# A fused adapter and FP8 layer on eight cores: eight weight maxima moved to the last chunk, one half of the sums of squares moved behind the next chunk's first screening

**Profiler page.** One profiled execution on the slowest core, in us unless ns is written; L12 is line 12 of the kernel. 1 busy time (PEld: TensorE's weight loads), 2 busy tenths in 40 slices (PEclk: granted clock), 3 DMA queues, 4 the chain that ended last, 5 costly groups with the idle time before them and its releaser, 6 DMA issues.

```text
span 233.3 us, 2614 instructions; the slowest of 8 cores (229.4 to 233.3 us)
## 1 busy us (share of the span) xinstructions
PE 213.4 (91%) x999; PEld 130.3 (56%) x999; DVE 143.0 (61%) x214; ACT 105.1 (45%) x101; POOL 51.7 (22%) x28
## 2 busy tenths in 40 slices
PE   0469999999989999999989999999999999798994
PEld 0338887545434444444434434478788788574443
DVE  0057726828783853857887998773345155389782
ACT  2367582486692591791570549120300220087610
POOL 0389994001051430430400000000002001006000
PEclk9999999999999999999999999999999999999999
DMA  5899999119999673073083000000000202139995
GB/s 73 278 307 352 338 324 267 71 6 276 278 308 317 259 210 152 0 209 151 3 209 151 0 0 3 0 0 0 3 0 0 90 1 64 49 110 300 209 292 175
DMA packets 10962, 34.04 MB, mean 146 GB/s; under 512 B 1600, under 2 KB 2112, under 8 KB 10944
## 3 DMA queue, kind: packets, MB, share of 16 engines
q1 hardware_dynamic: 9504, 30.48, 41.1%
q0 software_dynamic: 864, 3.21, 6.3%
q10 hardware_dynamic: 576, 0.11, 0.5%
HBM read 31.70 MB, written 2.10 MB: 145 GB/s over the span
## 4 chain that ended last, share of the span: by engine, by line
PE 71%; DVE 18%; DMA 5%; issue 3%; ACT 1%; SPq 1%; DVEq 0%
PE h_ps L472 28%; PE h_ps L474 10%; PE h_ps L571 7%; PE h_ps L492 6%; DMA w_land<-in_W 5%; PE h_ps L703 4%; DVE tok_max L945 3%; PE side L451 2%; DVE weight_maxima L986 2%; DVE weight_q L1199 2%; PE h_ps L639 2%; PE h_ps L503 2%; PE side L456 2%; DVE h_own L1185 2%; DVE sq_sum L951 1%
## 5 line engine op out<-in xcount | busy, mean ns | idle before, releaser
L472 PE MATMUL h_ps<-w,x 128*128 128x512 f16 x384 | 87.0, 380 | 0.3 <-DVE tok_max L945 0.3
L472 PEld LDWEIGHTS h_ps<-w,x 128*128 128x128 f16 x384 | 36.2, 98 | 46.3 <-issue 4.4
L945 DVE TENSOR_REDUCE tok_max<-h_ps 128x1 f32<-128x1024 f32 x29 | 35.3, 1223 | 31.9 <-PE h_ps L492 31.7
L474 PE MATMUL h_ps<-w_hi,x_hi 128*128 128x512 f32 x112 | 30.5, 421 | 11.2 <-ACT w_hi L768 8.9
L745 ACT ACTIVATE sq<-x 128x2048 bf16<-128x2048 f16 x12 | 22.9, 1905 | 31.9 <-DVE sq_sum L951 31.9
L474 PEld LDWEIGHTS h_ps<-w_hi,x_hi 128*128 128x128 f32 x112 | 22.2, 202 | 16.8 <-issue 11.8
L737 ACT ACTIVATE x<-x_land 128x1024 f16<-128x1024 f32 x24 | 23.7, 1045 | 8.3 <-issue 6.5
L397 POOL TENSOR_TENSOR w_sq_sum<-w_sq_sum,w_sq 128x1152 bf16<-128x1152 bf16 x7 | 17.2, 2458 | 42.6 <-ACT w_sq L751 42.6
L385 POOL TENSOR_SCALAR w<-w_land 128x1024 f16<-128x1024 f32 x8 | 24.1, 3025 | 9.8 <-DMA w_land<-in_W 9.8
L492 PE MATMUL h_ps<-b_hi,xa_hi 128*128 128x512 f32 x62 | 22.9, 459 | 1.9 <-DVE xa_hi L917 1.9
L402 POOL DMA_INDIRECT cand_x<-in_x_rows,cand_row x1 | 1.2, 1219 | 63.9 <-DVE cand_row L1048 63.9
(11 more groups left out here) (181 smaller groups left out, 252.6 us busy)
## 6 DMA issues: line engine op xcount, KB each, us to landing
x_land<-in_x_t SPq DMA_DIRECT2D x31, 512.0 KB, 6.6
weight_f<-in_weight SPq DMA_DIRECT2D x8, 512.0 KB, 14.4
w_land<-in_W SPq DMA_DIRECT2D x7, 512.0 KB, 14.5
res<-in_bias SPq DMA_DIRECT2D x4, 512.0 KB, 6.8
res<-in_x_rows POOLq DMA_DIRECT2D x4, 512.0 KB, 9.2
out<-res SPq DMA_DIRECT2D x7, 256.0 KB, 3.3
x_land<-in_x_t SPq DMA_DIRECT2D x2, 256.0 KB, 7.8
w_land<-in_W SPq DMA_DIRECT2D x2, 256.0 KB, 7.4
```

The lines of the kernel that those rows point to most:

```text
L472: nc.tensor.matmul(ps[:, hs], x_16[:, c % 2, k, tok(j)], w_16[:, k, hs], start=k == 0, stop=False)
L474: nc.tensor.matmul(ps[:, hs], x_hi[:, k, tok(j)], w_hi[:, k, hs], start=k == 0, stop=False)
L945: nc.vector.tensor_reduce(tok_max[:, n:n + 1], h, AX.X, ALU.max, apply_absolute_value=True).then_inc(screened, 1)
```

**Old kernel.**

| what | us |
|---|---|
| time, median of 3 runs (234.83 to 235.41) | 234.99 |
| span of the profiled execution, slowest core (1) | 233.3 |
| spans of the 8 cores | 229.4 to 233.3 |
| TensorE busy / VectorE busy | 213.4 / 143.0 |
| VectorE: one maximum of 128x1024 weights (L986) | 1.22 |
| VectorE: from its start to that of the instruction behind it | 1.25 |
| TensorE, chunk start without a wait (from 80.34): adapter product, first block, adapter term | 1.74, 3.45, 0.47 |
| TensorE, each further sequence: block, adapter term | 3.47, 0.47 |
| VectorE: screening of (7, 0) starts | 167.26 |
| indirect DMA of the candidate's row, issue to landing | 4.3 |
| TensorE: first transpose of the candidate's rows starts (L579) | 184.12 |

**Task.**

```python
# x: (32, 128, 1024), W and weight: (1024, 1024), A: (8, 16, 1024), Bm: (8, 1024, 16)
H = jnp.einsum('btd,od->bto', x, W)
xa = jnp.einsum('btd,brd->btr', x, A[adapter_idx])
h = H + jnp.einsum('btr,bor->bto', xa, Bm[adapter_idx]) * scalings[adapter_idx][:, None, None]
amax_x = jnp.max(jnp.abs(h))            # over all 32 sequences
amax_w = jnp.max(jnp.abs(weight))
x_scale = amax_x / (448.0 * 0.8)
w_scale = jnp.maximum(amax_x, amax_w) / (448.0 * 0.8)
out = x + einsum('bsd,od->bso', fp8(h / x_scale) * x_scale, fp8(weight / w_scale) * w_scale) + bias
```

**Patch.** The eight maxima of the weight rows stood one each behind the screenings of chunks 4 and 5; they now stand behind the first three screenings of chunk 7, three, three and two. The sums of the second half of chunk 1's squares stood behind the last screening of chunk 1; they now stand behind the first screening of chunk 2.

```diff
-SUMS |= {(0, 3): (0, 0), (1, 0): (0, 1), (1, 2): (1, 0), (1, 3): (1, 1)}
+SUMS |= {(0, 3): (0, 0), (1, 0): (0, 1), (1, 2): (1, 0), (2, 0): (1, 1)}
...
-BETWEEN = {(4 + k // 4, k % 4): (f"weight_max {k}",) for k in range(KT)}
+BETWEEN = {(OWN, j): tuple(f"weight_max {k}" for k in range(3 * j, min(3 * j + 3, KT))) for j in range(3)}
```

**Estimate beforehand.** TensorE was taken to bound the kernel where the change acts, waiting only for VectorE's late masks. A gain of 2.6 us against a cost of 4.0 us made it net 1.4 us slower: 236.3 us, range 235.0 to 237.3.

**Effect.** Run time went up by 1.3%.

The changed kernel takes 237.86 us (median of 4 runs, 237.45 to 238.46) against 235.20 us of the kernel before in its 4 runs; the ratio is 1.0128, 95% interval 1.0099 to 1.0157, or 3.0 us slower (0.0128 x 235.2). The forecast was 236.3 us with a range up to 237.3: the direction was right, the size was not.

The account below looks back on a forecast made before the run.

Parts of the forecast that it names:

- The gain at the chunk starts: Starts of chunks 2, 5 and 6: adapter terms no longer late, 1.1, 0.9 and 0.6 us back, together 2.6 us.
- The last screening 4.6 us late, TensorE idle for 3.6 us: Chunk 7: 4.6 us of 10.0 us of maxima do not fit; TensorE stalls 3.6 us at the mask's transpose.
- The cost of that delay: Chunk 7, candidate's row and mask come later against TensorE: cost 4.0 us, net 1.4 us slower.
- 0.5 us of slack: Candidate row's transfer after the last screening: lands at 183.65 against its use at about 184.1, 0.5 us left.
- What follows gives nothing back: After the candidate row's use: a chain of dependent steps on three engines, which recovers none of the delay.
- The way to a faster kernel: Slow sums vanish, other cores gain more, candidate's path loses only 2.6 us: 234.8 us; faster by over 0.3%: 0.08.

Follow-up runs that it names:

- the sums alone: Against the kernel before, only the sums of squares moved, behind the first screening of chunk 2; the weight maxima stayed in chunks 4 and 5; ratio 0.9944.
- the maxima alone: Against the kernel before, only the eight weight maxima moved, from chunks 4 and 5 to chunk 7; 238.60 us, ratio 1.0180.

**Why the prediction had the direction and not the size.**

The main cause of the outcome: eight weight maxima of 1.25 us, 10.0 us in all, were put into a stretch of chunk 7 where VectorE had 5.3 us of idle time. The last screening came 4.6 us late, and with it the row of the candidate sequence and its mask, for which TensorE idled 3.6 us; behind that idle time it worked at half its clock for a while on 7 of 8 cores. In the traces the stretch from the first correction product to the first transpose of the candidate's rows grew from 7.41 to 12.84 us (medians of 8 cores), 5.43 us; the relief of chunks 2, 5 and 6 gave 2.71 us back. With the maxima moved alone the kernel took 1.018 of the time before; with four of the eight kept in chunks 4 and 5, so that the rest fitted, the stretch was 7.40 us and the kernel took 0.990 of the time before, 231.9 us. That pair shows the cause.

Point by point:

- **The gain at the chunk starts, where TensorE no longer waits for VectorE's mask, forecast 2.6 us: right.** Measured 2.71 us (median of 8 cores; within 0.05 us the same on each). Taken apart, the sums alone gave 1.14 (forecast 1.1) and the maxima alone 1.56 (forecast 0.9 + 0.6). All of it reached the end: the sums alone made the ratio 0.9944.
- **The last screening 4.6 us late, TensorE idle for 3.6 us: right in size, one reading off.** Against the first correction product the screening starts 4.58 us later, and the idle time measured 3.63 or 3.64 us on all eight cores. The mask's transpose itself came 3.80 us later (4.08 to 7.88 us behind that product): in the kernel before, the mask was ready 0.83 us ahead of its use (179.96 against 180.79) and not 1 us, and the transpose started 0.16 us before the end that the trace gives the matmul ahead, which an idle time doesn't count.
- **The cost of that delay, forecast 4.0 us: this term failed, it was 5.4 us.** The forecast took the late screening less 0.5 us of slack as the whole price (4.1 us by its own terms, written as 4.0), with all that follows at its old durations. But on all cores but one the granted clock of TensorE fell to 0.50 around the end of the idle time, and the 14 correction matmuls behind it, 3.46 us before, took 4.65 to 6.23 us (median 5.05), which made the correction products and not the landing of the row the last thing to end. The two parts give the term: 3.80 us for the later mask and 1.59 us for the slower matmuls are 5.39 of the 5.43 us. With 14 idle-filling matmuls put into the wait the clock stayed at 1.00, they took 3.45 to 3.47 us, and the stretch shrank from 12.84 to 11.75 us: the clock is 1.1 us of the 5.4. The other 4.3 us are the 4.58 us of the late screening less the slack, which was 0.2 us and not 0.5: on the core that the forecast read, the row landed 0.48 us before its use, but on the median core 0.34 us, and with the added matmuls the transposes started 0.14 us behind the landing.
- **"What follows gives nothing back": right.** From the transposes to the last result 46.4 us before and 46.7 us after; the 0.3 us lie within the spread of 1 us between the cores and are not explained.
- **The way to a faster kernel did not come.** It had three parts. That part of the delay is covered by correction products, so that only 2.6 us are lost: 5.4 us were. That the sums leave the places where VectorE takes 2.48 us for one of 0.43 us: each core still has four such sums. That other cores gain more at the chunk starts: they gain the same 2.7 us.

With 2.71 us gained, a cost of 4.0 us would have given 236.5 us, and the 4.3 us of the delay alone 236.8 us, both inside the range up to 237.3; the 1.1 us of the clock carried the time over its upper end. The trace of the kernel before held no price for this: its granted clock was 0.997 to 1.000, the waits at the starts of chunks 2, 5 and 6 lasted under 1 us, and even the longest idle time of TensorE behind the last screening, 1.7 us, left the clock at 1.00. That an idle time of 3.6 us would come was forecast; what it would do to the engine afterwards was not asked.

The Trainium skill, page "TensorE: Matmul & The Clock Gate", section "What's actually happening", has the rule that was passed over: the throttled state is the default, activity releases it, and there are two levels, 1.2 and 2.4 GHz. This case agrees: the windows that lie wholly in one state read 0.50 or 1.00 and nothing between. Its section "HAM oscillation — how this bites in real kernels" tells of a kernel whose TensorE falls back to the lower level in waits between bursts of matmuls; here one wait did it, on 7 of 8 cores.

**What to carry to other kernels.**

Work moved off one wait must fit, by its durations and not by its count, into the idle time of the stretch where it lands: four maxima fitted into 5.3 us and the kernel won 1.0%, eight did not and it lost 1.3%. An idle time of TensorE longer than any that the trace already has can cost the delay and slower matmuls behind it as well, as on 14 of 16 cores in two kernels here: look at the granted clock right after it. Where a wait can't be shortened, matmuls that nobody reads can hold the clock: here 3.2 us of them made the kernel about 1 us faster. Not tried: the 14 correction matmuls don't use the mask and only stand behind its wait in TensorE's program; moved ahead of it, they would fill the idle time with work that has to be done anyway.

**What the runs showed of the hardware that was not expected.**

- One idle time, eight outcomes. After 3.63 to 3.64 us of idle time on every core of the changed kernel, the same 14 matmuls took 3.45 us on one core, 4.65 to 5.06 us on six and 6.23 us on one; with the maxima alone, 3.45 us on one, 4.82 to 5.06 us on four and 5.84 to 5.89 us on three. The slowest core sets the time. By the clock records of the traces the clock fell at different moments. Where it fell at most 0.69 us before the end of the idle time or up to 1.1 us after it (ten cores of the two kernels), the matmuls took 4.65 to 5.06 us. Where it fell 0.70 to 1.56 us before the end (four cores), it stayed low about twice as long and they took 5.84 to 6.23 us. That is an order in two traces; what decides the moment was not tried.
- On one core of the kernel with the maxima alone the clock fell to 0.50 a second time, from 204.5 to 207.9 us, behind an idle time of only 1.86 us that ended at 202.9; stretch C was 48.08 us there, against a median of 46.62. The kernel before had 1.7 us of idle time at the same place on one core and kept its clock.
- On the one core of the changed kernel whose clock held, the row's fetch was the bound: TensorE waited 0.84 us more for it, so even there the stretch took 12.24 us; its fetch landed 4.9 us after the issue, on the other cores after 4.4 to 4.7.
- A sum of 0.42 us took 2.48 us where GpSimd was in a sum of its own over bf16 data in SBUF. Timeline of the changed kernel, both engines:

```profile
67.01 2.79 POOL L397 TENSOR_TENSOR w_sq_sum<-w_sq_sum,w_sq 128x1152 bf16<-128x1152 bf16 x1 [2.56 <-ACT w_sq L751]
67.61 2.48 DVE L951 TENSOR_TENSOR sq_sum<-sq 128x512 bf16<-128x512 bf16 x1
70.12 0.42 DVE L959 TENSOR_TENSOR sq_chunk<-sq_sum 128x512 bf16<-128x512 bf16 x1
```

  The Trainium skill, page "SBUF — State Buffer", section "Terms", says that VectorE and GpSimd arbitrate for a shared pair of ports, and that the loser waits for the whole instruction. The trace agrees: VectorE's sum ends only after GpSimd's, at 70.09 against 69.80; spans of GpSimd are rough. All four sums of 2.48 us on each core of this kernel and of the kernel before lie so, behind a GpSimd sum that began 0.3 to 0.6 us earlier, and end 0.28 or 0.29 us after it. The slow sum moved along with the work, and it costs nothing where VectorE has time to spare.
